# A graph-network kernel in float32: the signal of a chunk's sum in the three plain gather stages is carried by a drain of TensorE

**Profiler page.** How to read it: one execution, slowest core, us unless ns; L and a number is a source line. 1 busy time by engine, 2 the same in 40 slices (tenths; PEclk the granted TensorE clock), 3 DMA queues, 4 the chain that set the end, 5 groups by cost and what they waited for, 6 DMA issues and landing times. The chain is left out here.

```text
span 12559.8 us, 146068 instructions
## 1 busy us (share of the span) xinstructions
PE 6173.3 (49%) x34361; PEld 3820.2 (30%) x34522; DVE 4382.5 (35%) x11997; ACT 2380.1 (19%) x4618; POOL 6399.4 (51%) x6688
## 2 busy tenths in 40 slices
PE   3999996233333337888888882233332321111111
PEld 2777772122222222333333331222222211111111
DVE  4888873122222224555555552111111111111111
ACT  1888871000000002222222220000000000000000
POOL 1000001666666655555555555666666656666666
PEclk9999995555555558888889885555555555555555
DMA  3222222111111111121111121111111111111111
GB/s 112 79 79 79 79 65 91 23 25 24 25 25 25 25 23 44 45 46 46 46 46 46 46 46 19 23 23 23 24 23 23 23 21 24 24 24 24 24 24 24
DMA packets 498703, 488.54 MB, mean 39 GB/s; under 512 B 242267, under 2 KB 296352, under 8 KB 498080
## 3 DMA queue, kind: packets, MB, share of 16 engines
q0 software_dynamic: 212992, 218.53, 9.4%
q1 hardware_dynamic: 285664, 269.47, 7.3%
HBM read 427.04 MB, written 61.15 MB: 39 GB/s over the span
## 5 line engine op out<-in xcount | busy, mean ns | idle before, releaser
L1349 PE MATMUL ps<-outs,mov 128*64 128x64 f32 x9984 | 1298.8, 313 | 2377.2 <-issue 1010.4
L624 POOL DMA_INDIRECT outs<-tab_u,idx x1664 | 1606.1, 965 | 1294.5 <-DVE idx L877 825.5
L801 DVE TENSOR_TENSOR acc<-acc,ps 64x64 f32 (+1 forms) x1664 | 350.0, 210 | 5382.0 <-remote 4354.4
L624 POOL DMA_INDIRECT mov<-tab_msg,idx x1664 | 1582.6, 951 | 1151.5 <-issue 505.7
L624 POOL DMA_INDIRECT mov<-tab_h,idx x1664 | 1582.5, 951 | 977.3 <-issue 493.4
L624 POOL DMA_INDIRECT mov<-tab_q,idx x1664 | 1579.5, 949 | 879.5 <-issue 509.3
L1349 PEld LDWEIGHTS ps<-outs,mov 128*64 128x64 f32 x9984 | 1133.7, 220 | 2602.9 <-issue 2251.2
L901 DVE TENSOR_TENSOR scr<-ps,scr 128x512 f32<-128x512 f32 x1664 | 1067.8, 685 | 403.9 <-PE ps L1478 159.4
L1486 PE MATMUL ps<-scr,w_bas 128*64 128x512 f32 x3328 | 1085.8, 736 | 0.0
L608 POOL MEMSET acc<- 64x13312 f32 x1 | 11.2, 11186 | 1675.9 <-ACT mov L1138 1675.9
L1478 PE MATMUL ps<-bas,pair 128*128 128x512 bf16 x1503 | 581.0, 439 | 566.6 <-DVE scr L901 502.2
(11 more groups left out here) (211 smaller groups left out, 8735.5 us busy)
## 6 DMA issues: line engine op xcount, KB each, us to landing
mov<-in_dst_row SPq DMA_DIRECT2D x832, 128.0 KB, 2.6
mov<-in_ea_T SPq DMA_DIRECT2D x416, 128.0 KB, 2.5
tab_msg<-outs SPq DMA_DIRECT2D x104, 256.0 KB, 2.0
mov<-tab_msg,idx POOLq DMA_INDIRECT x1664
outs<-tab_u,idx POOLq DMA_INDIRECT x1664
mov<-tab_h,idx POOLq DMA_INDIRECT x1664
mov<-tab_q,idx POOLq DMA_INDIRECT x1664
win<-tab_g SPq DMA_DIRECT2D x416, 32.0 KB, 2.3
```

The lines of the kernel that those rows point to most:

```text
L624: nc.gpsimd.indirect_dma_start(out=gat(e, u)[:, k, :], out_offset=None, in_=table, in_offset=bass.IndirectOffsetOnAxis(ap=idx[:, u, k:k + ...
L801: nc.vector.tensor_tensor(into, into, bank(banks[u % len(banks)])[0:rows, 0:W], ALU.add) \
L1349: last = mm(bank(banks[u % len(banks)])[0:width, 0:W], values(u)[:, k, :], sel(e, u)[:, k, :], start=k == 0, stop=k == TL - 1)
```

**Starting point.**

| | before |
|---|---|
| time, median of 3 (lowest to highest) | 12558.62 us (12554.08 to 12559.82) |
| time of the profiled execution | 12561.67 us |
| its span | 12559.8 us |
| GpSimd (POOL) busy | 6399.4 us, 51% |
| TensorE products (PE) busy | 6173.3 us, 49% |
| VectorE (DVE) busy | 4382.5 us, 35% |
| ScalarE (ACT) busy | 2380.1 us, 19% |
| mean granted TensorE clock | 0.672 of full |

**Reference program.**

```python
edge_index = jnp.stack([src, dst])              # 212,500 edges, sorted by dst; 12,500 nodes of 64 values, float32
x = x + L0(relu(layernorm(x)), ...)             # edge MLP, segment_sum over dst
x = x + L1(relu(layernorm(x)), ...)             # below: msg = Ht[edge_type, src], segment_sum, GRU
x = x + L2(relu(layernorm(x)), ...)             # interaction of both ends of an edge, segment_sum
x = x + L3(relu(layernorm(x)), ...)             # below: two SAGE convolutions
...
def _ggnn_forward(h, edge_matrix, ...):         # edge stage 1
    Ht = jnp.einsum('tmh,nh->tnm', A, h)
    msg = Ht[edge_type, edge_src]
    m_agg = jax.ops.segment_sum(msg, edge_dst, num_segments=N)
...
def _sage_conv(x, edge_index, W_l, b, W_r):     # edge stages 3 and 4
    msgs = x[src]
    agg = jax.ops.segment_sum(msgs, dst, num_segments=x.shape[0])
    return (agg / jnp.clip(cnt, 1.0)[:, None]) @ W_l + b + x @ W_r
```

**Modification.** Another instruction carries the signal.

`sum_stage` serves stage 0 (`e == 0`) and the plain stages (`e` = 1, 3, 4). In the plain stages the fourth product no longer raises the counter; a drain of TensorE, issued right behind it, does.

```diff
                     for k in range(TL):
                         last = mm(bank(banks[u % len(banks)])[0:width, 0:W], values(u)[:, k, :], sel(e, u)[:, k, :],
                                   start=k == 0, stop=k == TL - 1)
-                    last.then_inc(summed, 1)
+                    if e == 0:
+                        last.then_inc(summed, 1)
+                    else:
+                        nc.tensor.drain().then_inc(summed, 1)
```

**Outcome.** New time over old: 1.0096, so slower.

| | before | after |
|---|---|---|
| time, median | 12559.03 us (12554.08 to 12559.82) | 12678.76 us (12671.74 to 12686.95) |
| ratio | | 1.0096, 95% interval 1.0077 to 1.0116 |
| span of the profiled execution | 12559.8 us | 12676.9 us |
| GpSimd's pauses over 0.45 us in the three plain stages | 269, 1207 us | 361, 1326 us |
| the three plain stages, first to last gather | 2481, 2488, 2421 us | 2507, 2522, 2461 us |

The change costs 120 us, 1%. One disturbed run of the changed kernel, 15934.61 us, is left out; with it the median of the four would be 12682.85 us.

What follows compares the result with a forecast made beforehand. GpSimd's gathers were taken to bound the plain stages; TensorE's idle time would absorb 250 us of drains, leaving 20 us of later signals on top of the 12559.03 us before: 12,578 us predicted, range 12,545 to 12,640 us.

Steps and rivals of the forecast that it cites:

- 1248 times that is 250 us of TensorE time: Plain stages: an emptied array costs TensorE an estimated 0.2 us per chunk, 250 us over 1248 drains, absorbed by idle time.
- a later signal: Plain stages, when GpSimd stands still: signal 0.05 to 0.15 us later at 265 stalls, 13 to 40 us, taken as 20.
- a dear drain: Slower case in the plain stages: a drain costing 0.5 us per signal would give 12,690 us.
- The gathers' own time: Plain stages: 1664 indirect DMAs of 0.95 us each per stage bound the kernel; the change removes nothing.
- the number of stalls: GpSimd's stalls: 127 plus 24 in stages 3 and 4, about 114 in stage 1 scaled by waiting; 265 taken.
- a chain that starts with rows landing: At GpSimd's stalls: rows land, TensorE sums one or two chunks, VectorE makes indices, GpSimd goes on; one stall 5.24 us.
- The other way out: Signal-carrying product has its own cost; drain signals 0.1 us earlier at 265 stalls, about 12,530 us; faster by over 0.2%: 0.08.

**Why the prediction was wrong.**

**The outcome.** 12679 us against a forecast of 12578 us with a range up to 12640. The direction was right, the size six times too small (19 us for 120).

**The main cause.** The drain takes 0.55 us of TensorE's time per chunk (1.41 us from one chunk's start to the next at free pace, for 0.86 us), and TensorE has no spare time in the plain stages that would absorb it. Beside the streaming gathers it finishes its sums many microseconds late, and these sums are what GpSimd mostly stands waiting for: in 200 of its 361 pauses after the change, 1037 of 1326 us, the sum that frees the buffers was unfinished when GpSimd's last gather instruction ended. Four runs carry this. With the drain left in but the signal put back on the last product, the kernel was just as slow (1.0093 for 1.0096). With two more small products and no drain it was slower still (1.0142). With half of the products it was faster than before (0.9944). And without the gathers of those stages, where 1248 chunks pass in 2,044 us, the drain cost 611 us, with a lower granted clock at the same time whose share was not separated. The real kernel pays 120 us, most of it as more frequent pauses of GpSimd (269 pauses, 1207 us, before; 361, 1326 us, after).

**The step that failed.** "1248 times that is 250 us of TensorE time, which its idle time absorbs." The idle time was read from the records of the products, 1299 us busy in some 7,400 us. The trace after shows that the engine had unfinished sums in it: the drains, which last until a chunk's sum is finished, take 6,785 us together and up to 21 us each, and in the kernel before the add of a chunk comes a median of 9 to 16 us after its last product began, with its rows long there. Even the amount was short, 0.2 us per chunk for a measured 0.55, as it was taken from the recorded length of a product.

**The step after it.** The prediction let only a later signal count, 0.05 to 0.15 us at each of 265 stalls. The signal came 0.02 us later, and moving it back gained nothing. That term was near zero; the cost lay where the prediction had written it off. The prediction also priced a dear drain, with the signal 0.5 us later at each stall, at 12,690 us. That is close to the measured time by luck: the drain is dear, 0.55 us, but to TensorE's own time and not to the signal.

**What was right.** The gathers' own time did not move (mean 951 and 952 ns), the cost appears mostly as GpSimd's idle time, and the number of stalls was near (265 for 269 counted), in part by luck: the count it started from left out the first 500 us of stage 3, with 17 pauses, and took in the wait between two stages. The reading of the stalls was not right: they were put down to a chain that starts with rows landing. The gathered rows are complete 2.1 us after their DMA starts; it is the sums that are late.

**The other way out.** That the product which carries the signal has a price that the drain does without, so that the kernel would gain, found no support: with both a plain drain and the signal on the product the time was 12678.5 us, the same as with the signal on the drain.

**What the skill says to it.** The Trainium skill, TensorE: Matmul & The Clock Gate, section The mechanism (Part 3), says that matmuls finish in program order, so one increment on the last is enough. No run here tests the order; what they show is the price of the other way: a drain in its place brought the signal no earlier and cost 1%.

**What stays open.** Why TensorE's sums come late while GpSimd's gathers run was not found, only that it mostly stops without them. It is not the amount of multiplying: with half of the products and the drain, the drains lasted 6,384 us together for 6,785. Nor do the costs add up by one rule: the drain costs 21 us on half of the products (0.9964 against 0.9944) and 120 us on all, and two products with less time from chunk to chunk (1.28 us) cost more than the drain (1.41 us). A lower clock does not order the times either. The drained kernel stays at the lower level, 1.2 GHz, in the plain stages (granted clock 0.50), where the kernel before has short stretches at 2.4 GHz (0.51 to 0.52), as these rows over windows show (the window; busy time of PE, PEld, DVE, ACT, POOL; granted clock; DMA share; GB/s); but the kernel with half the products stays there too and is the fastest of those with gathers, and the one with two more products has the highest (0.54 to 0.55) and is the slowest. Before:

```profile
2250.00:4450.00 2200.00, 695.98 (x3686) 485.08 (x3686) 511.79 (x2164) 104.10 (x299) 1402.40 (x1476) 0.52 0.13 25
```

After, the same window:

```profile
2250.00:4450.00 2200.00, 724.67 (x3668) 495.33 (x3668) 502.04 (x2142) 103.15 (x296) 1382.32 (x1454) 0.50 0.13 24
```

**What to carry to other kernels.**

Leave the signal on the last product; here a drain added about half a microsecond of TensorE time per chunk and gave nothing back. Before idle time of TensorE is counted as room, compare when a sum's products start with when its reader is released: if the reader starts many microseconds later with nothing else to wait for, the engine has unfinished work, however empty its records look. And the time of an engine that is recorded as 10 to 30% busy is not free when others wait for it: here half of its work less was worth 0.6%, two small products more cost 1.4%.

**What the runs showed of the hardware that was not expected.**

- While GpSimd's indirect DMAs stream (one per 1.25 us, 23 to 25 GB/s), TensorE's float32 products of 64 columns, 0.11 us apart at free pace, were seen to start 0.7 and 1.4 us apart, and a finished sum comes up to 40 us after its last product is recorded as started. Without the gathers the longest drain fell from 21.4 to 5.5 us and the kernel from 12,472 to 7,170 us. The Trainium skill, SBUF — State Buffer, section Who interferes with whom, holds that a DMA never contends with a compute engine. These runs show TensorE's sums late beside gathers, but not that the transfers are the reason: whether it is the transfers, GpSimd's work for them or something else was not tried.
- With half of the products per chunk the sums were as late: the drains lasted 3.1 us in the median for 3.0, the longest 27.0 us for 21.4.
- Where GpSimd stood still before the sum it needed was finished, that sum came at most 6.4 us after GpSimd's last gather instruction had ended, in the median 3.7 us before the change and 3.3 us after it.
- The shortest drain of TensorE took 1.0 us from its start beside eight product records, and a second one right behind it adds 0.08 us.
